# A four-layer graph network: column sums of u from row-major rows on PE, without a table of u in true order

### Which function is being tuned?

```python
def _L2_gnn_ref(x, edge_index, edge_attr, ...):          # the query layer
    q = (x @ Wq + bq).reshape(n, H, DH)                  # H = 8, DH = 8
    ke, ve = k[src] + e, v[src] + e                      # e = edge_attr @ We + be
    logits = (q[dst] * ke).sum(-1) / sqrt(DH)
    p = exp(logits - segment_max(logits, dst)[dst])
    alpha = p / (segment_sum(p, dst)[dst] + 1e-16)
    out = segment_sum(alpha * ve, dst)                   # 0 for a node without edges
    x_r = x @ Wskip + bskip
    g = sigmoid(concat([out, x_r, out - x_r]) @ Wbeta)
    out = g * x_r + (1 - g) * out                        # "u" in the kernel
    mean, var = out.mean(axis=0), out.var(axis=0)        # over all 100,000 nodes
    out = (out - mean) * rsqrt(var + 1e-5) * gamma + beta
    return where(out >= 0, out, 0.01 * out)
```

### What does the change do?

Nodes without edges are now summed in the query layer itself. SP loads the rows of u, row-major, for 1,000 x 2 nodes of each pair from T3 into free halves of BIG1 and BIG2; PE multiplies them with a 0/1 mask UM (node without edges) as the two-column moving operand, eight matmuls for the sum; ACT squares the rows in place, and PE does the same eight again for the sum of squares; ACT copies the four columns out to STATU. UM is made once between layers 0 and 1, from MAP read back. TU, its stores, its gather, the transposes and the multiply behind it, and the sums STATD and STATF are dropped. The new step orders in PACE give PD lane lags of 0, 34, 281, 315 (before 0, 37, 241, 278) and layer 2 lags of 0, 133, 264, 401 (before 0, 170, 338, 503).

```diff
...
         XE, UE = (nc.dram_tensor(n, (D, E), F32).ap() for n in ("XE", "UE"))
-        TU = nc.dram_tensor("TU", (N, D), F32).ap()
         MAP = nc.dram_tensor("MAP", (N, 2), I32).ap()
...
         v = {n: VEC[:, k:k + 1] for k, n in enumerate(vec_names)}
-        STATD = sb("STATD", [128, 2, NB])
         STATE = sb("STATE", [128, 2, NQ])
-        STATF = sb("STATF", [128, 2, NQ])
+        STATU = sb("STATU", [128, 4, NQ])
+        UM = sb("UM", [TE, 2 * J, MP])
         SUMS = sb("SUMS", [128, 4])
         IDN = sb("IDN", [128, 128])
         AVG = sb("AVG", [128, 128])
         CEN = sb("CEN", [128, 128])
         ADD2 = MC[1][:, 0:128]
+        USUMS = MC[1][:, 128:130]
         ONES = BIG2[1][:, 128:256]
...
         MAPBUF = [b[0:MP, 0:W].bitcast(I32) for b in WD]
-        DTILE = [b[:, 512:1024] for b in BIG1]
+        UROWS = [(BIG1[l][:, 512:1024], BIG2[l][:, 0:512]) for l in range(L)]
+        MAPTILE = [b[0:MP, 0:W].bitcast(I32) for b in RW]
         XIN1, UIN1 = ([b[:, c:c + W] for b in BIG1] for c in (0, 512))
...
                     store_rows_of(PD, l, node_rows(T2, b)[:, half], row_tile(ROWS[l], 2 * D)[:, half, :, D:2 * D])
-                    store_rows_of(PD, l, rows_in_order(TU, node_at(b, half)), row_tile(ROWS[l], 2 * D)[:, half, :, 0:D])
                     store(PD, l, XN[:, bass.ds(node_at(b, half), W)], H[l][hs, :])
                     store(PD, l, UN[:, bass.ds(node_at(b, half), W)], MB[l][hs, :])
 
-            run(PD, loadsD, "res1", ("rows1", stores1), ("uq", stores3))
+            run(PD, loadsD, "res1", ("rows1", stores1), ("rows3", stores3))
 
...
 
+            for k in range(4):
+                sp.wait_ge(map_moved[k], 16 * (NT // 4))
+            for k, b in enumerate(MAPTILE):
+                sp.dma_start(b, map_v[:, k * W:(k + 1) * W]).then_inc(pdma, 16)
             wait_phase_done(sp, P0)
+            sp.wait_ge(starts, 5)
             first_credit(P1)
...
                 loads12(P2, i, l, q, own_x2, SAME, FIRST, NEGP)
-                for half, hs in enumerate(HALF):
-                    load(P2, l, S[l][2][hs, :], mask_of(LAST, 64, q, half))
+
+            def u_rows(i, l):
+
+                sp.wait_ge(urow_steps[l], (i * UROW_STEPS) + UROWS_DONE)
+                sp.nop(nofuse=True)
+                q = pair(i, l)
+                for k, o in enumerate(UROWS[l]):
+                    rows = node_rows(T3, q * 2 + k)
+                    for ps in PARTS:
+                        for half in range(2):
+                            sp.dma_start(o[ps].rearrange("p (h j c) -> p h j c", h=2, j=J)[:, half],
+                                         rows[ps, half, :, 0:D]).then_inc(urows_in[l], 16)
+
+            def more_u(i, l):
+                if not isinstance(i, int) or i + 1 < P2.n(l):
+                    u_rows(i + 1, l)
 
...
                 sp.sem_inc(turned_out[l], 16 * 4)
-            run(P2, loads2, "drn", ("u", turned2), ("um", more2), ("rowsu", lambda i, l: store_rows(P2, T3, i, l, 2 * D)))
+            for l in range(L):
+                sp.sem_inc(urow_steps[l], UROWS_DONE)
+                u_rows(0, l)
+            run(P2, loads2, "drn", ("s1", more_u), ("u", turned2), ("um", more2), ("rowsu", lambda i, l: store_rows(P2, T3, i, l, 2 * D)))
 
...
             wait_phase_done(g, P1)
-            gathers(P2, "dT", [(FIRSTC, TILE, D, T2), (DSTC, DTILE, D, TU)])
+            gathers(P2, "tT", [(FIRSTC, TILE, D, T2)])
 
...
 
+            t.wait_ge(starts, 4)
+            for l in range(L):
+                t.wait_ge(P0.s[l], P0.end(l))
+            for k in range(2 * J):
+                last = t.transpose(PA[k // J][0:TE, k % J * MP:(k % J + 1) * MP],
+                                   MX[k // 2][0:MP, k % 2 * TE:(k % 2 + 1) * TE], IDN[0:MP, 0:MP])
+            last.then_inc(ptr, 1)
+            t.wait_ge(starts, 5)
+
 
...
 
+            def u_sums(i, l, step, col):
+
+                q = pair(i, l)
+                t.wait_ge(urow_steps[l], (i * UROW_STEPS) + (UROWS_DONE + step))
+                t.nop(nofuse=True)
+                for c in range(2 * J):
+                    k, h, j = c // J, c // 2 % 2, c % 2 * 2
+                    last = mm(PB[l][:, W + col:W + col + 2], UROWS[l][k][0:TE, c % J * 128:(c % J + 1) * 128],
+                              UM[:, k * J + j:k * J + j + 2, bass.ds(q + NQ * h, 1)], c == 0, c == 2 * J - 1)
+                last.then_inc(urow_steps[l], 1)
+
             def layer2(i, l):
                 P = P2
-                yield from both_tiles(P, i, l, 14, 4 * J)
-                yield from pe(P, i, l, "own", lambda l: turn(PA[l], lambda j: DTILE[l][0:TE, j * 128:(j + 1) * 128]))
+                yield from both_tiles(P, i, l, 12, 2 * J)
                 yield from pe(P, i, l, "hold1", lambda l: mm(PA[l][:, 0:W], w_q, XD[l][:, :]))
 
                 def kv(l):
+                    t.wait_ge(urows_in[l], i * (16 * 8) + 16 * 8)
+                    u_sums(i, l, 0, 0)
                     sum_mm(PB[l][:, 0:W], (w_k, XS[l][:, :]), (w_ek, EA[l][:, :]))
                     return sum_mm(PA[l][:, 0:W], (w_v, XS[l][:, :]), (w_ev, EA[l][:, :]))
                 yield from pe(P, i, l, "qb", kv)
                 yield from pe(P, i, l, "vc", lambda l: mm(PA[l][0:40, 0:W], HSEL[:, :], H[l][:, :]))
 
                 def weights(l):
+                    u_sums(i, l, 3, 2)
                     mm(PA[l][:, 0:W], B8[0:40, :], RW[l][0:40, W:2 * W])
...
                 if (yield P.place("um")):
+                    t.wait_ge(urow_steps[l], (i * UROW_STEPS) + (UROWS_DONE + 5))
                     after(P, i, l, "um", True)
...
                 yield from gate(P, i, l)
-                yield from sum_of(P, i, l, STATD, 0, MB, "u")
-                yield from sum_of(P, i, l, STATD, 1, MB, "us")
 
...
                 yield from each(P, i, l, "tT", on(XS), on(PA), ACT.Copy)
-                yield from sum_of(P, i, l, STATF, 0, Y, "dm")
-                yield from sum_of(P, i, l, STATF, 1, Y, "hold0")
                 yield from each(P, i, l, "q", on(Y), on(PA), ACT.Identity, bias=v["bq"])
                 yield from each(P, i, l, "qk", on(WD), on(PA), ACT.Copy)
                 yield from each(P, i, l, "logit", on(SQ, 40), on(PA, 40), ACT.Copy, scale=float(H2) ** -0.5)
+                if (yield P.place("lg")):
+                    a.wait_ge(urow_steps[l], (i * UROW_STEPS) + (UROWS_DONE + 1))
+                    for o in UROWS[l]:
+                        a.activation(o[0:TE, :], o[0:TE, :], ACT.Square).then_inc(urow_steps[l], 1)
                 yield from each(P, i, l, "dw", lambda l: RW[l][0:40, :], lambda l: RW[l][0:40, :], ACT.Exp)
                 yield from each(P, i, l, "s1", on(SQ, 40), on(Y, 40), ACT.Ln, bias=v["tiny"][0:40, :])
                 yield from each(P, i, l, "dln", on(SQ, 40), on(SQ, 40), ACT.Exp, scale=-1.0)
+                if (yield P.place("xr")):
+                    a.wait_ge(P.s[l], P.at(i, l, "xr"))
+                    a.wait_ge(urow_steps[l], (i * UROW_STEPS) + (UROWS_DONE + 4))
+                    a.activation(STATU[:, :, bass.ds(pair(i, l), 1)], PB[l][:, W:W + 4], ACT.Copy).then_inc(urow_steps[l], 1)
                 yield from each(P, i, l, "xr", on(XS), on(PB), ACT.Identity, bias=v["bskip"])
...
                 yield from tt(P, i, l, "zg", on(MB), on(SQ), on(XS), ALU.mult)
-                yield from stage(P, i, l, "us", lambda l: d.tensor_copy(xu_rows(l, 0), turned_rows(PA[l])))
+                yield from stage(P, i, l, "outT3", lambda l: d.tensor_copy(xu_rows(l, 0), turned_rows(PA[l])))
 
...
             handed_on("agg0")
+            d.wait_ge(pdma, 16 * 20)
+            for k, b in enumerate(MAPTILE):
+                last = b.rearrange("p (n k) -> p n k", k=2)[:, :, 0]
+                link(d.tensor_scalar(MX[k][0:MP, 0:W // 2], last, float(N), None, ALU.is_lt))
+            d.sem_inc(starts, 1)
+            d.wait_ge(ptr, 2 + 4 * J + 3)
+            for k in range(2):
+                link(d.tensor_copy(UM[:, J * k:J * (k + 1), :], PA[k][0:TE, 0:J * MP].rearrange("p (j n) -> p j n", j=J)))
+            d.sem_inc(starts, 1)
 
             def held(P, i, l, back):
 
                 yield from tt(P, i, l, "tT", on(H), on(PB), on(MB), ALU.mult)
                 if not back:
-                    if (yield P.place("dT")):
+                    if (yield P.place("own")):
                         d.wait_ge(turned_out[l], i * (16 * 4) + 16 * 4)
-                    yield from tt(P, i, l, "dT", on(Y), on(PA), lambda l: S[l][2], ALU.mult)
-                yield from scans(P, i, l, "own" if back else "dm", ("hold0", "hold1"), "hold1" if back else "hold2", 1, on(XD), on(MA), on(H),
+                yield from scans(P, i, l, "own", ("hold0", "hold1"), "hold1" if back else "hold2", 1, on(XD), on(MA), on(H),
                       R64, R64, back=back)
...
             link(d.tensor_copy(ADD2[:, 64:128], ADD2[:, 0:64]))
-            link(d.tensor_reduce(SUMS[:, 0:2], STATD[:, :, :], AX.X, ALU.add))
```

(31 more changed lines are left out.)

### Where does the old version spend its time?

The page is one execution under the profiler, slowest core; times in us unless marked ns, Lnnn a source line. Parts: engine busy times, 40 slices in busy tenths (PEclk is TensorE's granted clock), DMA queues, the critical chain, the costliest instruction groups (busy, mean ns, idle before and its releaser), DMA issues.

```text
span 7054.3 us, 82492 instructions
## 1 busy us (share of the span) xinstructions
PE 5774.0 (82%) x14069; PEld 2388.5 (34%) x14069; DVE 5194.6 (74%) x7922; ACT 3593.3 (51%) x6256; POOL 4757.5 (67%) x3741
## 2 busy tenths in 40 slices
PE   4899988879968888888888884666666688878887
PEld 2444444434422222222222221333333333333333
DVE  3666666657769899999999983777777744458886
ACT  2888888866632222222222222333433377768886
POOL 4888888788878555555555205888888578877777
PEclk9999999989977777777777776877777799989999
DMA  2777777786532111111111103444444389985553
GB/s 63 186 186 187 188 182 188 181 139 116 119 79 37 35 35 34 34 34 34 34 34 34 33 6 72 119 116 119 113 118 119 82 201 215 215 181 111 118 114 74
DMA packets 971366, 755.65 MB, mean 107 GB/s; under 512 B 681089, under 2 KB 880267, under 8 KB 971144
## 3 DMA queue, kind: packets, MB, share of 16 engines
q1 hardware_dynamic: 783944, 598.95, 35.1%
q0 software_dynamic: 187200, 154.72, 11.6%
HBM read 405.02 MB, written 348.00 MB: 107 GB/s over the span
## 4 chain that ended last, share of the span: by engine, by line
PE 27%; DVE 19%; issue 16%; SPq 15%; POOL 15%; ACT 6%; DMA 2%; DVEq 1%; ACTq 0%; POOLq 0%
PE PA L817 17%; PE PB L817 9%; SPq L463 9%; POOL BIG L680 7%; POOL TILE L680 7%; DVE BIG L1314 5%; ACT SQ L1055 4%; SPq L448 3%; DVE XD L1314 3%; SPq L451 2%; DVE WD L1340 1%; DMA UN<-MB 1%; ACT XS L1171 1%; DVE Y L1340 1%; DVE H L1340 1%
## 5 line engine op out<-in xcount | busy, mean ns | idle before, releaser
L680 POOL DMA_INDIRECT TILE<-T,MAPV x800 | 1076.1, 1345 | 1186.2 <-issue 1177.1
L1055 ACT ACTIVATE SQ<-SQ 128x500 f32<-128x500 f32 (+2 forms) x1800 | 1094.7, 616 | 97.8 <-DVE SQ L1383 56.4
L1055 ACT ACTIVATE SQ<-PA,VEC 128x500 f32<-128x500 f32 x950 | 637.9, 671 | 699.5 <-PE PA L817 588.3
L817 PE MATMUL PA<-SQ,AVG 128*128 128x500 f32 x1200 | 693.3, 667 | 50.0 <-ACT SQ L1055 47.8
L783 POOL DMA_INDIRECT out<-ROWS,SCATI x400 | 530.8, 1327 | 217.2 <-issue 116.3
L696 POOL DMA_INDIRECT BIG<-x,DSTI x400 | 505.6, 1264 | 189.2 <-issue 121.3
L696 POOL DMA_INDIRECT BIG<-T,MAPV x400 | 492.0, 1230 | 201.9 <-issue 201.9
L696 POOL DMA_INDIRECT MAPV<-MAP,SRCI x400 | 538.3, 1346 | 123.9 <-issue 121.6
L680 POOL DMA_INDIRECT BIG<-TU,DSTI x400 | 526.9, 1317 | 121.9 <-issue 121.9
L727 POOL DMA_INDIRECT MAP<-MAPV,SCATI x400 | 505.9, 1265 | 122.0 <-issue 116.5
L696 POOL DMA_INDIRECT BIG<-x,SRCI x400 | 504.6, 1261 | 121.9 <-issue 121.9
(11 more groups left out here) (278 smaller groups left out, 12090.8 us busy)
## 6 DMA issues: line engine op xcount, KB each, us to landing
T<-ROWS SPq DMA_DIRECT2D x150, 448.0 KB
MA<-MASKS SPq DMA_DIRECT2D x400, 125.0 KB
T<-ROWS SPq DMA_DIRECT2D x300, 112.0 KB
XD<-xT SPq DMA_DIRECT2D x200, 125.0 KB
XG<-BIG POOLq DMA_DIRECT2D x50, 500.0 KB, 5.7
XN<-H SPq DMA_DIRECT2D x200, 125.0 KB
UN<-MB SPq DMA_DIRECT2D x200, 125.0 KB
MB<-MASKS SPq DMA_DIRECT2D x200, 125.0 KB
```

The costliest lines, as they stand in the source:

```text
L680: g.indirect_dma_start(tile[l][0:TE, c:c + cols], None, table, bass.IndirectOffsetOnAxis(index(q * J2 + h * J + j), 0)).then_inc(P.got[l], 16)
L817: return t.matmul(o, a, b, start=start, stop=stop)
L1055: a.activation(o(l), in_(l), f, **kw).then_inc(P.s[l], 1)
```

### How fast was the old version?

| | |
|---|---|
| time, median of 3 runs (lowest to highest) | 7053.71 us (7051.62 to 7055.5) |
| the profiled execution's own time; its span | 7056.81 us; 7054.3 us |
| busy share: PE, PE weight load, DVE, ACT, POOL | 82%, 34%, 74%, 51%, 67% |
| granted PE clock, mean of the span | 0.845 |
| chain that ended last: PE, DVE, issue, SP queue, POOL, ACT | 27%, 19%, 16%, 15%, 15%, 6% |

### Faster or slower?

Slower: a run takes 1.9% more time than it did.

The changed kernel takes 7186.46 us (median of 3 runs, 7179.39 to 7196.49) where the kernel before takes 7053.71 us: ratio 1.019, 95% interval 1.0167 to 1.0213, so 133 us slower. In the profiled executions (spans 7054.3 and 7194.8 us, 140.5 us apart) the whole difference lies in the query layer. It begins with POOL's first gather at 4285.6 us before and at 4287.2 us after, and its last sums are added up at 5654.3 and 5799.2 us: 1,369 us before, 1,512 us after, 143 us more.

A forecast was written before the change was run, and what follows sets the result against it. It took POOL's gathers to bound the query layer at 25.7 us for a pair; without TU's, 22 us, so 50 x 3.7 = 185 us saved, less a few for restart: 6,880 us, range 6,790 to 7,010.

The forecast's parts named there:

- POOL's gathers bound the query layer: Query layer before: 16 gathers per edge pair on POOL, one every 1.6 us, 25.7 us a pair, about 1,285 us for 50.
- about 175 us lay behind them: Query layer without TU gathers: 22 us for a pair, 50 x 3.7 = 185 us saved, less a few for pipeline restart.
- that price of nothing: PE, query layer: four transposes out, 16 short matmuls in, 17.3 to 22.5–26 us; a rising clock gives 22 us a pair.
- a busy share of about 90%: Query layer pace: DVE's 19.5 us of work at the softmax layer's 91% share makes 21.4 us for a pair.
- the clock rises with PE's busy share: Query layer: PE's clock expected to rise as its gaps close, as in the dense stage, 89% busy at 0.95.
- The strongest way to the other side: PE, query layer: short matmuls hold the clock down, 28.5 us a pair, 140 us more, about 7,195 us; slower had 0.10.
- the prediction's own upper figure for PE: Query layer: PE's work for a pair with the short matmuls, 22.5 to 26 us at the clock of before.
- the dense stage would not count: Dense stage loses 4 of 18 transfers and two ACT sums a pair, but is off the path: POOL's last scatter at 2001 us.

### Why was the prediction wrong?

The main cause of the measured outcome: the change moves the query layer's bound from POOL to two rings of waits (chains of waits that close on themselves from lane to lane) that it makes itself. One goes through PE's 16 two-column matmuls for each pair of blocks, the other through a load of u rows in the sync queue, which stands in the queue's order before its wait can be met. With seven eighths of those matmuls cut and the load moved behind the step it waits for, all else of the change kept, the kernel took 6906.57 us, 280 us less than the change's 7186.46.

- That POOL's gathers bound the query layer, and that about 175 us lay behind them, was right. With the gather of u replaced by plain loads in the kernel before, the time was 6885.32 us, 168 us less, and DVE, busy 87%, carried the chain of waits at 23.4 us for a pair. The forecast was 22 us for a pair and 6,880 us in all: the whole gain of the removal with nothing paid for what replaces it.
- The step that failed is that price of nothing: the matmuls were to be covered by a faster clock ("I expect the clock to rise as PE's gaps close") at 22 us for a pair, and the loads of u rows were not in the sum. In the query layer the clock fell, from 0.79 to 0.75, and a pair took about 29 us. The amount of PE's work was right by two errors that cancel: the 16 matmuls were put at 6.4 to 9.8 us for a pair and measured 5.2, the rest of PE's work was put at 16.1 us and measured 17.9 at the lower clock, together 23.1 us (716 of 900 us, for 31 pairs) in the forecast 22.5 to 26. But the step took a busy share of about 90% as always in reach. In the change PE was busy 80% and DVE 69%: DVE's two longest waits, 218 of its 281 idle us, were for PE, and PE waited 154 of its 184 idle us for ACT, in a fixed order of instructions over four lanes.
- That the clock rises with PE's busy share was read from the dense stage, 89% busy at 0.95. The softmax layer of the same kernel spoke against it: PE was busy 131 of 150 us there, 88%, at 0.72. With two wide matmuls in the place of seven of each eight short ones the query layer's clock was 0.83 and the time 7115.92 us.
- The strongest way to the other side was given as 7,195 us: the short matmuls hold the clock down, 26 us of PE work at 91%, 28.5 us for a pair. The time came within 9 us of it, in part by luck. The mechanism was partly right: exchanging the short for wide matmuls of about the same length gave back 70 us. The sum behind it was not what happened (23.1 us of work at 80%), and the sync queue was not in it. It was also given too small a chance, 0.10: the prediction's own upper figure for PE, 26 us, was already above the 25.7 us of a pair before.
- Wholly missing was the sync queue. In the change it stood still for 206 us in 1,000 us at one wait. Moving that load alone gave 14 us, less than the ranges separate; with the matmuls cut alone the time was 7024.32 us, and with both 6906.57. So the held queue cost 118 us once PE was out of the way, and next to nothing while PE was slower; the matmuls cost 162 us with the queue held and 266 us with it free.
- That the dense stage would not count was right in the time. Its last store was issued 45 us sooner, but the scatter on POOL ended only 11.7 us sooner, and the query layer began 1.6 us later than before. Where the 11.7 us went is not shown; the start of that layer lay between 4277 and 4293 us in the runs.
- Left open: why PE with a fifth of its time idle cannot go faster in this order; why the clock is lower with the short matmuls; and the last 21 us between 6885.32 and 6906.57 us, where two short matmuls, the squares, the new order and eight instead of four row loads for each pair remain.

### What carries over to other kernels?

Price the replacement as carefully as the removal: a bound taken away shows the next ring of waits, and the work that replaces it may be that ring. When an edit that should help does nothing, look whether a second ring of almost the same length hides it, and try both edits together before dropping either. In a queue that issues in order, place a transfer behind the step that its wait needs, since a wait there holds every lane.

### What did the runs show of the hardware that was not expected?

PE's granted clock (as a share of 2.4 GHz; 0.50 is the level of 1.2 GHz) did not go with its busy share. In the query layer it was 0.75 at 80% busy with the short matmuls, 0.83 at 73% with wide ones in their place, 0.70 at 84% with the short ones moved behind other matmuls, and with nearly all of them cut 0.79 at 68% with the load held and 0.84 at 73% with it moved. In the softmax layer before it was 0.72 at 88%, mostly with products of 500 columns whose stationary operand is only 36 wide on one side. The Trainium skill, "TensorE: Matmul & The Clock Gate", "Part 1: The HAM clock gate", says that the half clock is the default and that activity releases it. The trace shows both levels, and PE busy throughout at the half one from 4858 to 4862 us in the change. What of PE's work decides is not shown.

The loads of u rows take long to issue because there are eight of them for each pair: with the matmuls cut, eight in a row held the sync queue for 7.2 us from the first to the last (second line below: start, us, operation, count), 0.59 to 0.89 us each, where a store of XE took 0.54 us (first line).

```profile
4821.11 0.54 SPq L577 DMA_DIRECT2D XE<-XD  x1
...
4826.06 7.20 SPq L557 DMA_DIRECT2D BIG<-T  x8
```
